# A graph layer with linear attention: the division by the attention's denominators, from VectorE to ScalarE

## The edit

VectorE keeps the sum with 1e-6 and the reciprocal and signals a new semaphore. ScalarE waits for it and scales eight pieces of 128 x 32, one for each head, from PSUM to SBUF, ahead of its one-hot matrices of the fourth batch of the step. The signal for the transposition now comes from ScalarE. TensorE's next query products, which overwrite bank 5, wait for that signal too.

```diff
+        q_den_ready = sem("q_den_ready")
...
             def divide(t):
                 when(dve, tk_v, q_ps, t + 1)
-                when(dve, tk_v, q_mixedT_ps, t)
+                when(dve, tk_v, q_mixed, t)
                 res = B[5][:, :].rearrange("p (g n) -> p g n", g=KD)
                 den = q_den.rearrange("p (g h) -> p g h", g=KD)
                 ts(den, res[:, :, P:P + NH], 1e-6, ALU.add)
                 dve.drain()
-                dve.reciprocal(q_den, q_den)
-                dve.drain()
-                tt(mixed.rearrange("p (g h d) -> p g h d", g=KD, h=NH), res[:, :, 0:P].rearrange("p g (h d) -> p g h d", h=NH),
-                   den.unsqueeze(3).to_broadcast([P, KD, NH, DEPTH]), ALU.mult).then_inc(q_mixed, 1)
+                dve.reciprocal(q_den, q_den).then_inc(q_den_ready, 1)
...
+            def divided_heads(t):
+                when(act, tk_a, q_den_ready, t + 1)
+                when(act, tk_a, q_mixedT_ps, t)
+                for g in range(KD):
+                    for h in range(NH):
+                        at = h * DEPTH
+                        last = cp(mixed[:, g * P + at:g * P + at + DEPTH], B[5][:, g * D + at:g * D + at + DEPTH],
+                                  scale=q_den[:, g * NH + h:g * NH + h + 1])
+                last.then_inc(q_mixed, 1)
...
                     if h < 3 and (not isinstance(i, int) or i < NT):
                         query_terms(i, h)
+                    if h == 3 and (not isinstance(i, int) or i < NT):
+                        divided_heads(i)
                     onehots(i * BATCHES + h, h)
...
             def query_products(t):
 
                 when(pe, tk_t, q_terms, t + 1)
+                when(pe, tk_t, q_mixed, t)
```

## The computation

```python
# graph part: each node sums weighted rows of its neighbours
out = segment_sum(edge_weight[:, None] * h[fdst], fsrc, num_segments=n)

# attention part (8 heads of depth 32, feature map elu(x) + 1)
kv = einsum('blhd,blhe->bhde', k, v)
k_sum = sum(k, axis=1)
qkv = einsum('blhd,bhde->blhe', q, kv)
normalizer = einsum('blhd,bhd->blh', q, k_sum) + 1e-06
out = qkv / normalizer[..., None]
return out.reshape(b, l, D_MODEL) @ wo + bo
```

## Baseline

| what | value |
|---|---|
| median of three runs | 2330.55 us (2329.88 to 2330.63) |
| the profiled execution, its own time | 2330.51 us |
| its span | 2328.7 us |
| granted TensorE clock, mean | 0.976 |
| busy: TensorE matmul, VectorE, ScalarE, GpSimd | 89%, 49%, 50%, 59% |
| line 599 on VectorE, adds to the accumulator, 848 of them | 583.3 us busy, 688 ns each |
| line 1520 on TensorE, idle ended by VectorE's adds | 84.9 us (58.1 and 26.8) |
| the last of these adds on VectorE | starts at 1429.56 us, 0.69 us long |
| table load on ScalarE that ends its part of the phase | 1421.45 us |

### Profiler output for the unedited kernel

One profiled execution on the slowest core, in us unless ns is written; L12 is line 12 of the kernel. 1 busy time (PEld: TensorE's weight loads), 2 busy tenths in 40 slices (PEclk: granted clock), 3 DMA queues, 4 the chain that ended last, 5 costly groups with the idle time before them and its releaser, 6 DMA issues.

```text
span 2328.7 us, 50647 instructions
## 1 busy us (share of the span) xinstructions
PE 2080.0 (89%) x11974; PEld 1671.6 (72%) x11975; DVE 1133.8 (49%) x2127; ACT 1169.9 (50%) x2858; POOL 1380.0 (59%) x1399
## 2 busy tenths in 40 slices
PE   3999967899888889998888997669999999999997
PEld 2677755666666666666666674359999999999997
DVE  7987805565655565565656667462222222222221
ACT  6564545666666666666666665823333322222222
POOL 4706777777777777777777773014444444444443
PEclk9999988999999999999999998879999999999999
DMA  4010123333333333333333342666666666666663
GB/s 156 0 28 4 40 83 95 106 104 106 104 105 105 104 106 104 105 105 103 103 104 103 104 123 82 224 232 182 181 181 180 181 182 183 181 183 182 180 183 68
DMA packets 135357, 290.25 MB, mean 125 GB/s; under 512 B 28468, under 2 KB 76784, under 8 KB 135171
## 3 DMA queue, kind: packets, MB, share of 16 engines
q0 software_dynamic: 68736, 140.58, 24.2%
q1 hardware_dynamic: 66563, 149.00, 19.5%
HBM read 253.55 MB, written 34.37 MB: 124 GB/s over the span
## 4 chain that ended last, share of the span: by engine, by line
PE 56%; DVEq 13%; DVE 12%; issue 11%; POOL 6%; ACT 1%; DMA 1%; ACTq 0%; POOLq 0%; SPq 0%
PE B L1520 19%; PE B L1624 16%; PE B L1633 15%; POOL edge_rows L536 6%; DVE ACC L599 5%; DVEq L911 3%; DVEq L903 3%; PE B L1493 2%; DVEq L739 2%; DVE BIG L599 1%; ACT BIG L1187 1%; DVEq L910 1%; DVE W2A L599 1%; PE B L1612 1%; PE B L1562 1%
## 5 line engine op out<-in xcount | busy, mean ns | idle before, releaser
L553 POOL DMA_INDIRECT BIG<-table,W2A x848 | 802.3, 946 | 267.1 <-issue 227.6
L599 DVE TENSOR_TENSOR ACC<-ACC,B 128x512 f32 x848 | 583.3, 688 | 393.7 <-PE B L1520 277.9
L1187 ACT ACTIVATE BIG<-B,SMALL 128x128 f32<-128x128 f32 (+1 forms) x889 | 250.4, 387 | 531.1 <-PE B L1624 531.1
L1520 PE MATMUL B<-BIG,W2A 128*128 128x256 f32 x1696 | 418.6, 390 | 68.9 <-DVE ACC L599 58.1
L1520 PE MATMUL B<-BIG 128*128 128x256 f32 x1696 | 415.9, 389 | 38.9 <-DVE ACC L599 26.8
L1520 PEld LDWEIGHTS B<-BIG,W2A 128*128 128x128 f32 x1696 | 289.2, 189 | 174.2 <-issue 150.0
L1520 PEld LDWEIGHTS B<-BIG 128*128 128x128 f32 x1696 | 296.2, 190 | 150.4 <-issue 110.5
L1624 PEld LDWEIGHTS B<-BIG,W1A 128*128 128x128 f32 x3360 | 393.1, 193 | 9.9 <-DVE BIG L602 2.6
L1624 PE MATMUL B<-BIG,W1A 128*128 128x128 f32 x3360 | 394.0, 276 | 3.6 <-DVE BIG L602 3.6
L1633 PE MATMUL B<-W2A,BIG 128*128 x1680 | 381.8, 380 | 1.8 <-issue 1.1
L573 POOL DMA_INDIRECT out_dram<-BIG,SMALL x105 | 169.9, 1618 | 342.4 <-DVE BIG L602 324.7
(11 more groups left out here) (251 smaller groups left out, 1876.8 us busy)
## 6 DMA issues: line engine op xcount, KB each, us to landing
W1A<-in_w SPq DMA_DIRECT2D x105, 1024.0 KB
BIG<-table,W2A POOLq DMA_INDIRECT x848
W2A<-in_w SPq DMA_DIRECT2D x1, 8192.0 KB, 26.6
token_x<-BIG SPq DMA_DIRECT2D x24, 256.0 KB, 2.1
out_dram<-ACC SPq DMA_DIRECT2D x1, 6144.0 KB
W2A<-in_x SPq DMA_DIRECT2D x1, 3584.0 KB, 12.9
table<-ACC SPq DMA_DIRECT2D x2, 1792.0 KB, 8.8
W2A<-in_x SPq DMA_DIRECT2D x1, 2560.0 KB
```

The costliest lines, as they stand in the source:

```text
L553: pool.indirect_dma_start(G[h][:, u, :], None, table, bass.IndirectOffsetOnAxis(ap=dst_T[:, c:c + 1], axis=0)).then_inc(gath[h][u // 2], 16)
L599: return dve.tensor_tensor(o, a, b, op)
L1187: return nc.scalar.activation(o, i, fn, **kw)
L1520: last = mm(B[u][:, k * D:(k + 1) * D], OH[h % 2][:, u, k * P:(k + 1) * P], G[h][:, u, :], start=True, stop=True)
```

## A guess before measuring

The prediction took VectorE as pacing the phase at 20.36 us a step, with GpSimd's gathers capping the gain at 20.0 us. Recovering 5.3 us of waiting and 1.9 us of tail, together 7 us, gave 2323.5 us, range 2320.5 to 2328.

## Timing with the edit

New time over old: 0.9963, so close to no change.

The changed kernel takes 2321.96 us (median of seven runs, 2320.9 to 2322.86), the kernel before 2330.63 us (seven runs, 2329.88 to 2331.3): 8.67 us less. The ratio is 0.9963, with a 95% interval of 0.9952 to 0.9975. The profiled execution took 2321.76 us, its span is 2320.0 us.

What follows compares the result with a forecast made beforehand.

Steps and rivals of the forecast that it cites:

- its sum: Whole kernel: 5.3 us of GpSimd's waiting and 1.9 us of tail, together 7 us, giving 2323.5 us.
- VectorE paced the old kernel: Graph sums with attention: VectorE has no slack in its 20.36 us step, 0.35 us a step slower than GpSimd.
- The gain is capped by the gathers: Same steps: GpSimd's 16 gathers need 20.0 us, so most of VectorE's 25 us over 49 steps is capped.
- 5.3 us of GpSimd's waiting: GpSimd's waits for TensorE, 35.8 us less 100 usual gaps of 0.305 us, can be recovered: 5.3 us.
- 1.9 us of tail: End of the phase: VectorE's last add would end 0.9 us after the last matmuls, 1.9 us earlier.
- VectorE's saving of 0.5 us a step: A multiplication of 0.42 us and a drain leave VectorE: about 0.5 us a step, 25 us over 49 steps.
- the 0.15 that was counted on: VectorE's step was to fall to about 19.85 us, below GpSimd's 20.0 us.
- ScalarE has room: Before the fourth batch's one-hots: eight pieces at 0.25 us, 2 us, stay off the path; one-hots ready before TensorE takes them.
- the feared 0.5 us each: Rival: pieces of 0.5 us or more delay the fourth batch's one-hots, 15 us in all; slower by over 0.2%: chance 0.06.

## Looking back

### Why the prediction was right in its cap and in its way, and where its sum was off

The main cause of the 8.7 us: in the phase where graph sums and attention run together, VectorE's queue had been the pace, at 20.36 us a step. Taking the multiplication off it brings the step to 19.94 us, and the 49 steps with attention end 19.6 us sooner after their start (954.0 us from the first reciprocal to the last, 973.6 before). Only 7.2 us of that reach the end of the phase, because the last sums need the last gathered rows, and GpSimd's gathers take 1059.3 us from the first to the last at their own pace, about 20.0 us for the 16 of a step. What the steps gained is lost again in the last four, which have no attention: from the last reciprocal to the start of the last add it was 81.0 us and is now 93.0 us.

The buffers explain this. In the old kernel VectorE fell behind the gathers: the first add behind the 49 steps starts 20.9 us after its gather, so the rows of the last steps lay ready and the sums could catch up. In the changed kernel that add starts 6.3 us after its gather and there is little to catch up; TensorE then waits 15.0 us for rows in 22 pieces. The last add starts 6.9 us after its gather in the old kernel and 5.1 us in the changed one.

**VectorE paced the old kernel: right.** With the multiplication done twice the kernel took 2354.3 us, 23.5 us more, which is the added 0.48 us in each of 49 steps, with nothing absorbed.

**The gain is capped by the gathers: right.** A slower VectorE cost 23.5 us, a faster one by nearly the same amount gained 8.7. Gathers made a little shorter (64 rows instead of 128 in every second one, the others being left out of the sums) changed nothing in the old kernel, 2330.3 us. In the changed kernel they took the time to 2310.8 us, 11.2 us less, for a chain of gathers that is 10.2 us shorter. They left the 49 steps as they were, 954.1 us from the first reciprocal to the last, and took 11.0 us from the stretch behind them (82.0 us instead of 93.0). So the cap lies on the end of the phase and not on the step. With the cap nearly gone, 19.5 us of VectorE's saving came out, the two kernels with shorter gathers compared.

**What could be recovered: 5.3 us of GpSimd's waiting and 1.9 us of tail: right, both nearly to size.** GpSimd waited for TensorE 5.3 us beyond its usual gaps before, all of it from 1053 us on, once the ring was full, and not at all after. From the first to the last gather the changed kernel takes 1059.3 us instead of 1064.7. The last add ends 1.10 us behind the last matmuls instead of 2.75, and from the start of the last gather to the start of the last add it is 5.1 us instead of 6.9, so the tail gave 1.7 to 1.8 us. Together 7.2 us of the phase, where 7 was said.

**VectorE's saving of 0.5 us a step: off, it is 0.42.** The multiplication's 0.42 us and its drain left, but the gap before the next add grew from 0.83 to 1.05 us. The step came to 19.94 us, just below the 20.0 us of 16 gathers. This cost nothing in the sum, since the cap hid it, but the margin was about 0.06 us a step and not the 0.15 that was counted on. That gap is ended by TensorE, and no run shortened TensorE's part, so it isn't shown how much of the 19.94 us is VectorE's alone.

**ScalarE has room: right.** An estimated 2 us for the eight pieces measured 1.53, the one-hots came ready 3 us before TensorE took them, and with the pieces done twice the kernel took 2323.3 us. ScalarE's pieces cost 0.19 us each, from start to start, so the feared 0.5 us each stayed away. One piece lasts longer than that, 0.30 us on average, and they overlap, as the sum by line of ScalarE's part of the phase shows (busy time, mean ns of one):

```profile
L1185 ACT ACTIVATE W1A<-B,W1A 128x32 f32<-128x32 f32 x392 | 74.9, 304 | 17.8 <-DVE W1A L889 17.4
```

The Trainium skill, "ScalarE: Activation LUTs", section "Rules for kernel authors", budgets about 0.3 us for an ACTIVATE whose bias is a pointer operand, and 0.83 ns for an element, by which a single piece of 32 columns is an estimated 0.33 us. Here the scale and not the bias is the pointer; the trace's 0.30 us for one is close to it, but eight in a row took 1.53 us and not eight times as much.

**The missing term: 2.7 us behind the phase, less 1.2 us ahead of it.** The sum put both at nothing. In the two profiles the rest of the kernel, from the first statistics on, takes 895.7 us instead of 898.4, and the phase starts 1.2 us later. At the router's first products the granted clock is at its lower level in both kernels. In the changed one it is back at 1.00 from 1439 us on, 5.7 us after TensorE resumed; in the old one it was not steady at 1.00 until 1451 us, 11.5 us after it resumed. A second such step comes in the set-up of the experts, where the lead of the changed kernel grows by 1.1 us over one group of small products (the same 14 matmuls take 2.61 us in the old kernel and 1.50 us in the changed one). Part of this is not the change's: the same stretch takes 896.6 us in the kernel slowed by 23.5 us and 897.4 us in the old kernel with shorter gathers. With one profile a kernel, the cause of this last 1.5 us stays open.

### What to carry to other kernels

Before crediting time taken off the pacing engine, measure the pace of the next engine over the same step, and how far it runs ahead: here VectorE's 20.36 us stood before GpSimd's 20.0, and of some 20 us taken off VectorE only 7 could be had. What is recovered is the second engine's waiting beyond its usual gap, plus the lag of the first one at the end of the phase; both stand in the old trace. The cap need not show in the steps themselves: here every step kept its saving, and the loss came at the end, where the old kernel had buffered rows to catch up on and the changed one had not. Adding to the pacing engine has no such cap, so the price of a slower kernel isn't the mirror of the gain of a faster one.

### What the runs showed of the hardware

**The price of an indirect gather on GpSimd is by the instruction, hardly by its rows, between 64 and 128 rows.** It took GpSimd 0.91 us for 64 rows where one for 128 rows took 0.96, both with a gap of 0.30 us behind. Bytes halved in every second gather took the traffic of the old kernel from 105 to 77 GB/s, and the chain of gathers of the changed one, where nothing held GpSimd up, from 1059 to 1049 us. The windows view of the old kernel from 900 to 1100 us, with full and with shorter gathers, columns as in its header:

```profile
core 0: us, PE busy (x) PEld busy (x) DVE busy (x) ACT busy (x) POOL busy (x), PEclk, DMA share, GB/s
900.00:1100.00 200.00, 179.37 (x792) 131.05 (x793) 119.88 (x197) 124.65 (x236) 150.74 (x160) 1.00 0.36 105
```

```profile
900.00:1100.00 200.00, 179.36 (x792) 130.80 (x790) 119.85 (x198) 124.86 (x237) 145.58 (x157) 1.00 0.28 77
```

**The pacing engine was the least busy one.** In this window VectorE shows 119.88 us busy of 200, 60%, under TensorE, GpSimd and ScalarE. Its step is full all the same: gaps of 0.36 us stand before the adds and of 0.69 to 0.94 us before each batch. In the kernel's text a register load, the working out of an address and a drain stand there; the profile doesn't list them one by one, so what fills the gaps is read from the text and not measured. The Trainium skill, "Perfetto Trace Analysis", section "Identifying the Most-Contended Engine", takes the engine with the highest occupancy as the one to improve first, and judges TensorE by MFU and the busy share of its weight loads instead. Here the weight loads are 131 of 200 us, and occupancy points to GpSimd with 151 us. But doubling a 0.42 us instruction on VectorE cost 23.5 us, while shorter gathers on GpSimd gained nothing in that kernel, so VectorE was the one to relieve.

**TensorE's clock after a pause.** TensorE stood still for 11.98 us before the router in the old kernel and for 10.24 us in the changed one. The windows view of the changed kernel, then of the old one, at the same places of the work:

```profile
1433.00:1436.00 3.00, 2.65 (x10) 1.67 (x11) 2.74 (x11) 2.71 (x7) 0.00 (x0) 0.50 0.52 175
1436.00:1439.00 3.00, 3.00 (x10) 1.19 (x9) 3.00 (x10) 1.01 (x3) 0.00 (x0) 0.55 0.26 87
1439.00:1442.00 3.00, 1.65 (x10) 0.81 (x9) 2.24 (x14) 2.15 (x5) 0.00 (x0) 1.00 0.04 15
```

```profile
1439.00:1442.00 3.00, 2.53 (x10) 1.67 (x11) 2.73 (x11) 2.72 (x7) 0.00 (x0) 0.50 0.51 171
1442.00:1445.00 3.00, 3.00 (x13) 1.07 (x11) 3.00 (x10) 1.13 (x3) 0.00 (x0) 0.74 0.27 91
1445.00:1448.00 3.00, 1.08 (x6) 0.82 (x6) 2.24 (x14) 2.02 (x5) 0.00 (x0) 0.83 0.01 2
1448.00:1451.00 3.00, 3.00 (x13) 1.22 (x12) 3.00 (x11) 2.19 (x6) 0.00 (x0) 0.60 0.51 172
```

The granted clock is 0.50 in both (1.2 of 2.4 GHz) when work resumes. In the changed kernel it rises once and stays; in the old one it rises and falls back to a mean of 0.60 before it stays up. Two of the six profiles show such a second fall, those with the longest pauses, 11.98 us and 12.38 us (the old kernel with shorter gathers), and their stretch from the first statistics on is the longest, 898.4 and 897.4 us. The other four, with pauses of 10.24 to 11.23 us, rise once and take 895.7 to 896.7 us. One profile each doesn't show which is the cause. Between the last add and the stretch where both run at full clock, the lead of the changed kernel grows from 6.04 us to 7.5 us.
